# One place for the three GELUs of a group in ScalarE's order, with new orders of the layer stage on all engines

### What is the reference?

```python
def attn_layer(x, Wqkv, qs, ksc, Wo):
    qkv = x @ Wqkv                       # 128 -> 3 * 1024
    q, k = l2norm(q) * qs, l2norm(k) * ksc
    q, k = rotary(q), rotary(k)          # times cos/sin tables
    return local_attention(q, k, v) @ Wo # banded causal softmax, window 32

def ffn_layer(x, g, bln, W1, b1, W2, b2):
    xn = (x - mu) / jnp.sqrt(var + 1e-05) * g + bln
    a, gate = jnp.split(xn @ W1 + b1, 2, -1)          # 341 columns each
    return a * jax.nn.gelu(gate, approximate=False) @ W2 + b2

for i in range(6):
    x = attn_layer(shift_tokens(x), ...) + x
    x = ffn_layer(shift_tokens(x), ...) + x
```

### What does the change do?

On ScalarE, `g0` stood at lag 7 and `g1` and `g2` at lag 5, so that the GELUs of one group lay in two slots, with Exp and Ln between them. Now all three stand at lag 7, in one slot, and between them are only phases that run with either table (the Exp phases `1s07` and `1s17` are of the other kind in that slot, and so are skipped). A group so needs two table loads where it needed four. All four engines have a new list for the stage, and the merging constants are new too; no phase is added, dropped or altered, and the lists of the other stages stay.

```diff
 C_ORDER = {
-    "pe": "1k04 1p07 1k14 1p17 2g07 2o8 1o8 1b15 1a15 2g15 1q13 1a05 2g25 1b05 2a15 1v05 1q03 1v16 1y7 1s5 2a07 "
-          "1x2 2tr4 2a26",
-    "act": "1v06 1e5 1v17 1o08 1h5 1o18 1x3 1s06 1k04 1p07 2tr5 1k14 1p17 1s16 2g07 1b15 1a15 1q13 2g15 1a05 "
-           "2g25 1f05 2sh3 1b05 1f15 1q03",
-    "dve": "2a09 1s17 2a28 1u07 1k05 1k15 2o9 1l15 1o9 1i07 2ep5 1d21 1l05 1u17 2sh4 1q14 1n5 1d31 1d10 2tr5 "
-           "1i17 2a16 1q04 1s06 1r04 2ag4 1r14 1d42",
-    "pool": "1q06 1k06 1k16 1p08 2sh6 1p18 1d3 1q15 1n16 1n06",
+    "pe": "1k04 2g06 1v05 1p17 1k14 2a07 1o8 2tr5 2a18 1b05 1a05 1q03 1a15 2g26 2o8 2a27 2g16 1b15 1x2 1v16 "
+          "1q13 1y7 1s5 1p06",
+    "act": "1o09 1o19 1p08 1k05 2g07 1s07 1k15 1v06 1p18 1s17 1b06 1q04 1a06 1a16 1f06 2g27 2g17 2tr6 1f16 1b16 "
+           "2sh4 1q14 1x3 1v17 1e5 1h5",
+    "dve": "2a29 1l16 1d32 1i18 1n6 1q15 1r05 1s07 2sh5 1r15 1s17 1k05 2a19 2ag5 2a08 1u07 1d21 1d43 1k15 2ep5 "
+           "1o9 2tr5 1l05 1d10 1i07 1q04 1u17 2o9",
+    "pool": "1q05 1p07 1k15 1p17 1d1 1n05 1n15 2sh4 1q14 1k04",
 }
...
-SLOT = {"ab": 12.999, "c": 11.246, "de": 24.357}
+SLOT = {"ab": 12.999, "c": 11.235, "de": 24.85}
 BEGIN = {
     "ab": {"pe": 0.0, "act": -19.09, "dve": -26.15, "pool": -23.17},
-    "c": {"pe": 428.13, "act": 426.37, "dve": 418.35, "pool": 408.78},
-    "de": {"pe": 3171.62, "act": 3143.0, "dve": 3143.34, "pool": 3118.64},
+    "c": {"pe": 427.18, "act": 417.37, "dve": 414.34, "pool": 433.05},
+    "de": {"pe": 3174.29, "act": 3142.0, "dve": 3144.62, "pool": 3134.36},
 }
```

### What did one profiled run look like?

The page is one execution under the profiler, slowest core; times in us unless marked ns, Lnnn a source line. Parts: engine busy times, 40 slices in busy tenths (PEclk is TensorE's granted clock), DMA queues, the critical chain, the costliest instruction groups (busy, mean ns, idle before and its releaser), DMA issues.

```text
span 4187.5 us, 149316 instructions
## 1 busy us (share of the span) xinstructions
PE 4011.8 (96%) x61520; PEld 2984.8 (71%) x61520; DVE 3257.5 (78%) x9273; ACT 3507.5 (84%) x10255; POOL 2652.6 (63%) x2245
## 2 busy tenths in 40 slices
PE   7999989999999999999999999999999889999999
PEld 5766656666766666766766766766666568888888
DVE  4666679998888888888888888888888567777675
ACT  3555579999999999999999999999999756666665
POOL 3444467887777777777777777787777433333331
PEclk9888889999999999999999999999999889999999
DMA  3000000000000000000000000000000100000000
GB/s 107 4 4 4 4 2 5 5 4 5 29 4 5 5 16 18 3 5 5 30 5 5 3 30 5 5 4 5 8 30 10 32 4 5 5 4 4 5 4 7
DMA packets 65246, 46.33 MB, mean 11 GB/s; under 512 B 29220, under 2 KB 63032, under 8 KB 63800
## 3 DMA queue, kind: packets, MB, share of 16 engines
q1 hardware_dynamic: 64568, 36.78, 3.0%
HBM read 28.48 MB, written 2.10 MB: 7 GB/s over the span
## 4 chain that ended last, share of the span: by engine, by line
PE 39%; ACT 37%; DVE 6%; issue 2%; POOL 0%; ACTq 0%; POOLq 0%; DVEq 0%
PE ps L573 33%; ACT BIG L929 17%; ACT BIG L921 14%; PE ps L577 6%; ACT ps L921 3%; ACT L936 3%; DVE BIG L1169 3%; DVE sm L1180 1%; ACT sm L929 1%; DVE BIG L1177 1%; DVE BIG L1174 1%; POOL BIG L1591 0%; ACT XS L921 0%; DVE y_sb L1174 0%; DVE st L1357 0%
## 5 line engine op out<-in xcount | busy, mean ns | idle before, releaser
L573 PE MATMUL ps<-WB,BIG 128*128 128x128 f32 (+2 forms) x8576 | 1933.0, 363 | 36.8 <-DVE BIG L1177 34.1
L921 ACT ACTIVATE BIG<-ps 128x512 f32<-128x512 f32 (+6 forms) x3296 | 1545.0, 525 | 373.7 <-PE ps L577 201.7
L1591 POOL TENSOR_TENSOR BIG<-BIG,sm 128x512 f32<-128x512 f32 (+1 forms) x864 | 1221.5, 1425 | 545.4 <-DVE sm L1344 325.5
L573 PEld LDWEIGHTS ps<-WB,BIG 128*128 128x128 f32 (+1 forms) x8576 | 1147.1, 192 | 379.0 <-issue 232.1
L1591 POOL TENSOR_TENSOR BIG<-BIG 128x512 f32<-128x512 f32 x768 | 969.1, 1279 | 143.0 <-DVE BIG L1169 143.0
L1180 DVE TENSOR_REDUCE sm<-BIG 128x8 f32<-128x512 f32 (+3 forms) x1472 | 872.7, 611 | 148.2 <-ACT BIG L929 143.4
L577 PE MATMUL ps<-t_ident,BIG 128*128 128x128 f32 (+1 forms) x6016 | 890.6, 280 | 50.5 <-DVE BIG L1174 20.6
L577 PEld LDWEIGHTS ps<-t_ident,BIG 128*128 128x128 f32 (+1 forms) x6016 | 715.5, 144 | 310.5 <-issue 171.2
L573 PEld LDWEIGHTS ps<-BIG 64*64 64x64 f32 (+2 forms) x37888 | 612.5, 131 | 363.3 <-issue 81.6
L573 PE MATMUL ps<-BIG 64*64 64x64 f32 (+4 forms) x37888 | 736.5, 225 | 65.6 <-issue 21.3
L929 ACT ACTIVATE BIG<-ps,sm 128x64 f32<-128x64 f32 (+1 forms) x3104 | 693.9, 378 | 6.0 <-DVE sm L1180 2.3
(11 more groups left out here) (117 smaller groups left out, 2742.4 us busy)
## 6 DMA issues: line engine op xcount, KB each, us to landing
WB<-in_Wqkv SPq DMA_DIRECT2D x6, 1536.0 KB, 7.2
XS<-y_sb SPq DMA_DIRECT2D x96, 63.0 KB
y_sb<-in_ctx SPq DMA_DIRECT2D x16, 256.0 KB, 3.7
WB<-in_Wo SPq DMA_DIRECT2D x6, 512.0 KB, 9.0
x_sb<-in_x SPq DMA_DIRECT2D x8, 256.0 KB, 4.6
WB<-in_F_W SPq DMA_DIRECT2D x1, 2048.0 KB, 9.6
WB<-in_F_W SPq DMA_DIRECT2D x8, 256.0 KB, 4.9
out<-x_sb SPq DMA_DIRECT2D x8, 256.0 KB, 2.3
```

The costliest lines, as they stand in the source:

```text
L573: return te.matmul(o, l, r, start=start, stop=stop, skip_group_check=not check)
L921: return se.activation(o, i, ACT.Copy)
L1591: return pe_.tensor_tensor(o, a, b, op)
```

### How long did it take before?

| | before |
|---|---|
| median of 3 runs | 4194.47 us (4191.34 to 4196.38) |
| the profiled execution | 4189.46 us, span 4187.5 us |
| TensorE (PE) busy | 4011.8 us, 96% of the span |
| ScalarE (ACT) busy | 3507.5 us, 84% |
| VectorE (DVE) busy | 3257.5 us, 78% |
| GpSimd (POOL) busy | 2652.6 us, 63% |
| table loads of ScalarE | 191, 245.1 us |

### What was predicted before the run?

The prediction took TensorE alone to bound the layer stage after the change. Of 27 us of TensorE's waiting it took 24 us as won: 4194 less 24 gives 4170 us, 8 times in 10 between 4138 and 4206.

### What happened to the run time?

New time over old: 0.9979, so close to no change.

| | before | after |
|---|---|---|
| median of 20 runs each | 4195.43 us (4186.03 to 4204.82) | 4186.85 us (4179.13 to 4196.27) |
| the profiled execution's span | 4187.5 us | 4183.4 us |
| TensorE busy in the span | 4011.8 us | 4019.4 us |
| ScalarE busy in the span | 3507.5 us | 3425.9 us |

The ratio is 0.9979 (95% interval 0.9971 to 0.9986): 8.6 us or 0.2% faster, about a third of the 24 us that were forecast.

The account below looks back on a forecast made before the run.

Parts of the forecast that it names:

- 24 us that were forecast: Whole kernel: of 27 us of TensorE waiting in the layer stage, 24 us come back, 4194 to 4170 us.
- about 122 us of loads: ScalarE in the layer stage: four table loads per group become two, about 95 fewer at 1283 ns, 122 us less.
- the gain is capped by TensorE's own work: Layer stage: TensorE keeps the same products, so only its waiting comes back, 1% of roughly 2740 us, 27 us.
- and so it alone becomes the limit: Layer stage: ScalarE falls from 98% to about 94% busy, leaving TensorE, with the same products, as the only limit.
- The way to the other side: Layer stage: late evictions stop TensorE on a PSUM bank, 1 us per group, about 4240 us; slower by over 0.2%: 0.18.

### Why was the prediction right in its direction and wrong in its size?

**That ScalarE would lose about 122 us of loads, and that time behind ScalarE would be worth something, was right.** The loads went from 69 to 35 per 1000 us, 1283 ns each. The Trainium skill, page "ScalarE: Activation LUTs", section "What ACT_TABLE_LOAD costs", states 1283 ns too, and the trace agrees; it adds a drain of about 1380 ns to each switch, 2.66 us in all, and there the trace differs. ScalarE's timeline of the kernel after, from 2040 us (start, length):

```profile
2040.77 1.28 ACT L936 ACT_TABLE_LOAD   x1
2042.07 0.69 ACT L929 ACTIVATE BIG<-ps,t_b 128x512 f32<-128x512 f32 x1
...
2050.67 1.28 ACT L936 ACT_TABLE_LOAD   x1
2051.96 0.49 ACT L929 ACTIVATE sm<-sm 128x32 f32<-128x32 f32 x2
```

The next activation starts 1.30 and 1.29 us after the load did. The measurement decides: a switch costs 1.3 us here.

**That the gain is capped by TensorE's own work was right; its size was met in the total alone.** The forecast put what TensorE could win back at 27 us, the idle time seen in front of its products, and took 24 of it. With the old order kept and two of the four loads of each group left out (one GELU replaced by Identity) the kernel took 4173.6 us, 21.8 us less than before (11 to 26 by its interval); with all four left out it took 26.6 us less. In the new orders without loads it took 32.7 us less, with TensorE busy for 99.8% of the stretch. By the same idle time a group was to lose 0.56 us (27 us over 48 groups). It lost 0.26 us with two loads left out, from 56.97 to 56.71 us, and 0.35 to 0.40 us with all left out. So 13 of the 21.8 us come from the repeating part that the prediction reasoned about and 9 us from elsewhere, and that the total came near 24 us was in part luck.

**The step that failed was "and so it alone becomes the limit".** The prediction subtracted the loads from ScalarE's busy time, took the rest for slack (about 94% busy forecast, 95% measured), and put the cost of the new orders at nothing in its sum. The main cause of the small outcome is that the new orders, in the four layers where only the lists differ, gave back what the two loads had freed: the period stayed at 56.97 us, where the old order with two loads fewer ran at 56.71 us. That is 0.26 us per group, some 13 us of the 21.8 us, and 8.6 us were left.

What shows it is the same load in both orders. ScalarE is 95% busy in the old order with two loads fewer (1712.3 of 1800 us) and in the kernel after (1714.8 of 1800 us), and idle for 87.7 and 85.2 us. With 2.57 us of loads more per group the old order, which is then the kernel before, goes from 56.71 to 56.97 us, and ScalarE's idle time shrinks to 30.3 us: most of it was slack. With the same 2.57 us put back into the new orders three slots ahead of the GELUs, the period goes from 56.97 to 59.99 us (4318 us in all), and ScalarE is still idle for 83.5 us: next to nothing of it was slack. 30 us of these waits stand behind VectorE (one reduction out of a shared buffer, one step of the norms), the others behind TensorE, and all stay as long as they were. ScalarE isn't the limit alone either. With one product of each group computed twice in the new orders, 0.86 us more for TensorE, the period rose by 0.70 us; so additions to either engine are paid for the most part or in full. In the run with the two loads put back the chain of waits lies on ScalarE for 52% of the stretch and on TensorE for 37%: each waits for the other in turn.

Which wait carries the 0.26 us, and which of the four lists brings it, was not tried on the chip: the waits were measured together, and all lists changed at once.

**The way to the other side was named, but by the wrong mechanism and price.** It was to be a late eviction that holds one of six PSUM banks in turn, at 1 us per group. In the kernel after, TensorE's wait once per group is for the inputs of the scores behind ScalarE's last eviction, up to 0.3 us (4.2 us in 1000), and the new orders cost 0.26 us per group. The bank is a near danger, though: with a pair of loads in front of the second GELU of each group (`g2`) TensorE stood for 2.0 us per group on that product's bank, and the kernel took 4342 us. With the pair three slots ahead it took 4318 us, so of the 147 us over before only 24 us went with the place, a lower granted clock included.

**What stays open.** The steady part gives none of the measured 8.6 us (1823.1 against 1823.2 us for four layers, and 1824.0 against 1823.3 us in a second pair of traces). The rest of the kernel gives it on average over the runs, and two pairs of traces don't show in which stretch. The two loads alone, left out in the old order, also brought about 9 us outside the steady part, which would fit; and the lists of one kernel with the merging constants of the other were not tried.

### What carries over to other kernels?

A busy share below 100% isn't slack by itself, and neither is a long idle time: the same 95% was mostly slack in one order and none in the other. Which it is can be found by loading the engine more. Waiting that was only leisure shrinks; waiting that the order forces stays, and the period pays for the whole load. And where a change bundles a saving with a new order, try the saving alone in the old order first: here it was worth 22 us alone and 9 us with the order.

### What did the runs show of the hardware?

ScalarE pays 1283 ns for a table load, and the next activation starts 1.3 us after the load's start, with no further drain to be seen.

The steady part of the layer stage repeats from execution to execution within 0.05% (56.97 and 57.00 us before, 56.97 and 56.98 us after), while whole executions of one kernel spread over 17 to 25 us. The first 600 us are less regular: TensorE's granted clock goes back and forth between its levels of 1.2 and 2.4 GHz there, with 153.6 us at the lower one in the first trace of before and 136.5 us in that of after, although the lists of the first stage are the same.

Inside the stage the lower level came back mostly in the two runs in which TensorE waited longest for ScalarE. With the pair of loads in front of `g2`, where it stood 2.0 us once per group, the mean grant was 0.98 to 0.99 and 88.7 us between 600 and 3200 us ran at the lower level; with the pair three slots ahead, where its longest wait was 1.6 us, 20.5 us did; before and after, none.

In the start times of the trace, TensorE goes from a record of 512 columns to the next one in 0.43 us (the median of some 1200 between 1000 and 2800 us), but to a first 64x64 record in 0.52 us at the least (of 158, before and after alike): each such entry into the small products takes 0.09 us more, and it is counted as busy.
